# Storing the result's rows of a vision tower with GpSimd's indexed transfers in place of the sync engine's plain ones

**Profile.** One profiled execution on the slowest core, in us unless ns is written; L12 is line 12 of the kernel. 1 busy time (PEld: TensorE's weight loads), 2 busy tenths in 40 slices (PEclk: granted clock), 3 DMA queues, 4 the chain that ended last, 5 costly groups with the idle time before them and its releaser, 6 DMA issues. The chain is left out here.

```text
span 1882.5 us, 39406 instructions
## 1 busy us (share of the span) xinstructions
PE 1750.3 (93%) x14816; PEld 1466.5 (78%) x14816; DVE 1245.8 (66%) x2276; ACT 732.5 (39%) x1072; POOL 266.5 (14%) x176
## 2 busy tenths in 40 slices
PE   7989999999999679999978898986799999999998
PEld 6868888788888558888856666764688888888887
DVE  5636545654664777767675777777777767677766
ACT  4424434443443332222235676663222222222222
POOL 4040000000000120100132333332010010100100
PEclk9999999999999889999987999897899999999999
DMA  6210000000000100000000000001000000000002
GB/s 243 97 45 2 1 0 0 2 1 0 0 1 1 58 23 9 9 16 0 1 4 1 2 2 1 0 1 35 1 12 14 8 17 8 8 17 8 8 0 90
DMA packets 14526, 35.16 MB, mean 19 GB/s; under 512 B 2800, under 2 KB 8048, under 8 KB 13552
## 3 DMA queue, kind: packets, MB, share of 16 engines
q1 hardware_dynamic: 10560, 27.27, 4.3%
q0 software_dynamic: 1728, 6.29, 0.9%
q10 hardware_dynamic: 2160, 0.48, 0.2%
HBM read 29.84 MB, written 4.19 MB: 18 GB/s over the span
## 5 line engine op out<-in xcount | busy, mean ns | idle before, releaser
L99 PE MATMUL e_gu<-e_xt_hi,e_w_hi 128*128 (+1 forms) x768 | 305.5, 398 | 0.0
L99 PE MATMUL e_gu<-e_xt_hi,e_w_lo 128*128 (+1 forms) x768 | 305.2, 397 | 0.0
L690 DVE SCALAR_TENSOR_TENSOR h<-e_dn,e_comb,h 128x256 f32 (+1 forms) x736 | 304.3, 476 | 1.0 <-PE e_dn L99 0.9
L99 PE MATMUL e_gu<-e_xt_lo,e_w_hi 128*128 (+1 forms) x768 | 303.8, 396 | 0.0
L576 ACT CAST e_hid_hi<-e_hid 128x512 fp32r<-128x512 f32 x192 | 119.1, 620 | 323.6 <-DVE e_hid L702 323.6
L99 PE MATMUL e_dn<-e_w_hi,e_hid_hi 128*128 128x256 f32 x768 | 217.2, 283 | 14.0 <-DVE e_hid_lo L484 12.6
L99 PE MATMUL e_dn<-e_w_hi,e_hid_lo 128*128 128x256 f32 x768 | 218.3, 284 | 0.0
L99 PE MATMUL e_dn<-e_w_lo,e_hid_hi 128*128 128x256 f32 x768 | 218.0, 284 | 0.0
L573 ACT ACTIVATE e_gated<-e_gu 128x512 f32<-128x512 f32 x192 | 114.9, 598 | 263.6 <-PE e_gu L99 263.5
L484 DVE TENSOR_TENSOR e_hid_lo<-e_hid,e_hid_hi 128x512 fp32r<-128x512 f32 x184 | 127.4, 692 | 124.3 <-ACT e_hid_hi L576 124.2
L702 DVE TENSOR_TENSOR e_hid<-e_gated,e_gu 128x512 f32<-128x512 f32 x192 | 132.0, 688 | 107.5 <-PE e_gu L99 62.2
(11 more groups left out here) (228 smaller groups left out, 3447.5 us busy)
## 6 DMA issues: line engine op xcount, KB each, us to landing
pa_x<-in_x SPq DMA_DIRECT2D x7, 1536.0 KB, 6.4
e_w_in<-in_we SPq DMA_DIRECT2D x24, 384.0 KB, 3.0
w_qk_in<-in_wa POOLq DMA_DIRECT2D x8, 512.0 KB, 4.6
out_h<-h SPq DMA_DIRECT2D x8, 512.0 KB, 2.9
w_attention_in<-in_wa POOLq DMA_DIRECT2D x4, 512.0 KB, 4.3
pa_x<-in_x SPq DMA_DIRECT2D x6, 256.0 KB, 5.6
pa_w_in<-in_W SPq DMA_DIRECT2D x6, 128.0 KB, 5.2
pa_w_in<-in_W SPq DMA_DIRECT2D x1, 256.0 KB, 5.8
```

Source lines behind the costliest of these rows:

```text
L99: mm = eng.matmul(out, lhs[a], rhs[b], start=start and n == 0, stop=stop and n == len(terms) - 1)
L690: last = dve.scalar_tensor_tensor(row, p_dn[u][:, c, :], weight, row, ALU.mult, ALU.add)
```

**Timings so far.**

| what | value |
|---|---|
| times of three executions, us | 1885.39, 1885.13, 1883.64 |
| median, us | 1885.13 |
| span of the profiled execution, us | 1882.5 |
| TensorE matmul busy, share of the span | 1750.3 us, 93% |
| VectorE busy | 1245.8 us, 66% |
| ScalarE busy | 732.5 us, 39% |
| GpSimd busy | 266.5 us, 14% |
| GpSimd's transfers (queue q0): packets, MB | 1728, 6.29 |
| the stores of the result: issues, KB each, median us to landing | 8, 512.0, 2.9 |

**Computes.**

```python
h = _L0_tok_ref(x, ...)                              # patches to tokens
h = h + _L0_attn_ref(_layernorm(h), ...)
h = h + _L0_ffn_ref(_layernorm(h), ...)              # 8 experts
h = h + _L1_attn_ref(_layernorm(h), ...)
h = h + _L1_ffn_ref(_layernorm(h), ...)              # 16 experts
return h

def _L1_ffn_ref(x, ...):
    xf = x.reshape(-1, H)
    combine = _route(xf, router_weight, router_bias)  # 4 experts of each row, the others 0
    out = jnp.zeros_like(xf)
    for e in range(E):
        g = xf @ w_gate[e].T
        u = xf @ w_up[e].T
        y_e = jax.nn.silu(g) * u @ w_down[e].T
        out = out + combine[:, e:e + 1] * y_e
    return out.reshape(B, S, H)
```

**Change tried.** The result's rows are stored by GpSimd. A table in SBUF, `row_at`, holds for each block and partition the number of the row (128 times the block, plus the partition), written once by an `iota` in the last phase's preparation. After its last weight split GpSimd waits for each tile as the sync engine did, and then makes one indirect transfer for each of the tile's four blocks, 128 rows of 1 KB, whose destination rows are read from a column of the table. The sync engine's eight stores and its wait for them are gone; GpSimd waits for the 32 transfers.

```diff
+        if out is not None:
+            row_at, rows_ready = sb("row_at", [P, BLOCKS], mybir.dt.int32), sem("rows_ready")
...
         @block.sync
...
-            if out is not None:
-                for t in range(TILES):
-                    sp.wait_ge(added, (experts - 1) * TILES + t + 2)
-                    rows = slice(CH * t, CH * (t + 1))
-                    sp.dma_start(out[:, rows, :], core.h[:, rows, :]).then_inc(stored, 16)
-                sp.wait_ge(stored, 16 * TILES)
...
         @block.gpsimd
...
+            if out is not None:
+                pool.iota(row_at[:], [[P, BLOCKS]], base=0, channel_multiplier=1).then_inc(rows_ready, 1)
             pool.memset(b["restart"][:], 1.0).then_inc(added, 1)
...
+            if out is not None:
+                pool.wait_ge(rows_ready, 1)
+                for t in range(TILES):
+                    pool.wait_ge(added, (experts - 1) * TILES + t + 2)
+                    for block_at in range(CH * t, CH * (t + 1)):
+                        pool.indirect_dma_start(out=out, out_offset=bass.IndirectOffsetOnAxis(ap=row_at[:, block_at:block_at + 1], axis=0),
+                                                in_=core.h[:, block_at, :], in_offset=None,
+                                                bounds_check=TOKENS - 1, oob_is_err=True).then_inc(stored, 16)
+                pool.wait_ge(stored, 16 * BLOCKS)
...
-    build(nc, dram, out.rearrange("(b p) n -> p b n", p=P))
+    build(nc, dram, out)
```

**Outcome.** The kernel now needs 0.91% more time.

| | kernel before | changed kernel |
|---|---|---|
| median, us | 1884.64 (4 runs) | 1899.53 (4 runs) |
| lowest to highest, us | 1883.64 to 1885.39 | 1896.18 to 1906.47 |
| ratio, 95% interval | 1 | 1.0091 (1.0077 to 1.0105) |
| span of the profiled execution, us | 1882.5 | 1896.9 |
| GpSimd busy, us | 266.5 | 297.1 |

The account below looks back on a forecast made before the run. TensorE sets the pace until GpSimd's stores fall behind: 32 issues of 1.2 us from 1852.0 us end at 1890.4, a 2.5 us landing ends the span near 1893, a time of 1895.6. Predicted 1895 us, range 1887.5 to 1907.

Parts of the forecast that it names:

- Only the last store was on the path, and GpSimd would replace it by a chain of issues: At the span's end, one 0.37 us store issue and its landing give way to four successive GpSimd issues and a landing.
- GpSimd is idle there and the iota costs nothing: GpSimd is 0.00 us busy from 1848 to 1880 us; the iota, long before the stores, should cost nothing.
- An indexed issue costs twice a plain one, 1.2 us in the sum: Each indexed store issue takes 1.0 to 1.3 us, against 0.57 plain and 0.97 left by tiles, so GpSimd falls behind.
- The issues start at 1852.0 us, right where the sync engine's did: All 32 GpSimd issues run back to back from 1852.0 us, ending at 1890.4 us at 1.2 us each.
- A landing of 2.5 us behind the last issue: After the last GpSimd issue ends at 1890.4 us, its data takes about 2.5 us to land.
- With the landing the span ends: The last landing, about 2.5 us after 1890.4 us, ends the span near 1893 us; nothing is added after it.
- the predicted 1892.9: Span end near 1893 us: issues end at 1890.4 us, then a landing of about 2.5 us.
- The way in which it would not have been slower: Indexed issues cost hardly over 0.57 us, GpSimd keeps up, time 1887.4 us; chance of within 0.2% 0.14.

**Why the prediction was right, and where its terms were off.**

**The main cause of the loss is that GpSimd makes indexed issues more slowly than their data arrives.** One takes 0.98 us with a gap of 0.30 us behind it, on average 1.34 us over the 32, while VectorE finishes four blocks' worth of rows every 3.9 us or 0.97 us a block. So GpSimd never waits after its first transfer, has 13 of 32 still to start when the result is complete, and starts the last one 15.75 us after that; before the change the last store started at once. The span had 3.3 us left behind the last addition before the change and 21.3 us after it. With the indices taken away and the 32 transfers left on GpSimd, an issue took 0.54 us, GpSimd waited about 2 us before every tile but the last, and the kernel was 0.23% slower than before, not 0.91%. With only the last tile's four transfers indexed it was 0.24% slower.

The steps of the prediction, one by one:

- *Only the last store was on the path, and GpSimd would replace it by a chain of issues.* Right. After VectorE's last addition the span had 3.3 us left before the change and 21.3 us after it.
- *GpSimd is idle there and the iota costs nothing.* Right. GpSimd had idled 37.7 us before its first transfer, and VectorE's busy time (1245.8 and 1245.9 us) and TensorE's (1750.3 and 1749.3 us) stayed what they were. The iota took 0.16 us, some 560 us before the stores.
- *An indexed issue costs twice a plain one, 1.2 us in the sum.* That it costs more than the tiles leave, so that a backlog builds up, was right. The size was short, and the reason given for it, 128 row numbers to read and to turn into addresses, was mostly wrong: with half the rows the issue fell by only 0.08 us, from 0.986 to 0.905. "Twice the plain price" came near by luck, as no row had an indexed issue. The operation itself, 0.98 us, was in reach, but the 0.30 us of gap behind each was not seen in plain transfers, which follow each other without one (four in 2.13 us), and six issues beside TensorE's and VectorE's work took 1.21 to 1.44 us. The mean of 1.34 us in place of 1.2 gives 4.5 us over 32.
- *The issues start at 1852.0 us, right where the sync engine's did.* The sync engine starts its last store 0.02 us behind the addition; GpSimd's first came 0.98 us behind it (first tile's addition ended at 1848.45, transfer at 1849.43). That is 0.95 us.
- *A landing of 2.5 us behind the last issue.* The time to landing counts from the start of the issue, so that only 2.4 - 1.0 = 1.4 us of it stands behind the issue's end; this term was 1.1 us too large.
- *With the landing the span ends.* This step was missing a term. GpSimd's queue then drained for 2.68 us, and the span ended 3.1 us after the landing.

The prediction had 13.8 us from the last addition to the end, and 13.8 + 4.5 + 0.95 - 1.1 + 3.1 = 21.3, which is what the trace has. These terms make the prediction 7.5 us short. That the time, 1895 us against 1899.53, is off by only 4.5 us is luck in part: the profiled execution reached the last addition 3.5 us sooner than the one before the change, so that its span of 1896.9 us is only 4.0 us above the predicted 1892.9. From span to time the prediction added 2.6 us, put down ahead of it to the host's start and end of the program; in the runs that have both, the time lies 1.7 to 2.3 us above its own span, and none shows what that consists of. The range held because it allowed for issues up to 1.5 us.

*The way in which it would not have been slower* was a price near the plain 0.57 us. With 32 plain transfers on GpSimd that case was made: an issue took 0.54 us and GpSimd kept up as stated, though four issues and the drain left the kernel 0.23% slower, with an interval of 0.07% to 0.38% on both sides of the 0.2% that the prediction named as the limit for "not slower".

What each kernel has after the last addition:

| kernel | last transfer starts after, us | drain, us | end of span after, us |
|---|---|---|---|
| before, sync engine, 8 plain | 0.0 | 0.007 (sync) | 3.3 |
| GpSimd, 8 plain | 0.3 | 0.71 | 4.8 |
| GpSimd, 32 plain | 2.1 | 2.68 | 7.4 |
| sync engine 7 plain, GpSimd 4 indexed for the last tile | 5.0 | 0.40 | 8.2 |
| GpSimd, 32 indexed, half the rows | 12.2 | 2.68 | 17.6 |
| changed kernel, 32 indexed | 15.75 | 2.68 | 21.3 |

The differences of the last column from 3.3 us (1.5, 4.1, 4.9, 14.3, 18.0) lie inside the intervals of all five ratios, which at 1885 us are -0.4 to 6.8, 1.3 to 7.2, 1.3 to 7.5, 8.9 to 17.0 and 14.5 to 19.8 us.

For the transfers that are issued plainly by GpSimd, the Trainium skill ("DMA: Bandwidth & Descriptors", Anatomy of one DMA — SWDGE (gpsimd) path) gives 2.0 us and the bytes at 436 GB/s; an estimate from it is 2.3 us for 128 KB and 3.2 us for 512 KB. The traces agree: from issue to landing it took 2.1 and 3.3 us. None of that is what made the kernel slow, as the landings overlap each other. The same page of the Trainium skill (Issuing engine by pattern) names the sync engine for simple stores, and here too the traces agree, as the eight plain stores had 3.3 us behind the last addition on that engine and 4.8 on GpSimd.

Six of the first seventeen indexed issues took 1.21 to 1.44 us, once a tile, and these 1.9 us in all are part of the 4.5. Two of GpSimd's rows, each with the row of VectorE's subtraction `e_hid_lo` that was running when the issue began, the first pair from the changed kernel and the second from the one that stores half the rows:

```profile
1859.06 1.44 POOL L543 DMA_INDIRECT out_h<-h,e_row_at  x1 [0.30 <-issue]
1858.95 0.69 DVE L486 TENSOR_TENSOR e_hid_lo<-e_hid,e_hid_hi 128x512 fp32r<-128x512 f32 x1 [0.69 <-ACT e_hid_hi L583]
...
1863.03 0.91 POOL L543 DMA_INDIRECT out_h<-h,e_row_at  x1 [0.30 <-issue]
1862.44 0.69 DVE L486 TENSOR_TENSOR e_hid_lo<-e_hid,e_hid_hi 128x512 fp32r<-128x512 f32 x1 [0.69 <-ACT e_hid_hi L583]
```

All six began with 0.35 to 0.58 us of such a subtraction left, and each was longer by that rest less about 0.1 us: 0.23 to 0.26 us longer with 0.35 to 0.38 left, 0.46 us with 0.58 left. With half the rows the two long ones (1.26 and 1.35 us) had 0.44 and 0.57 us left, and two that began with 0.1 us left kept 0.91 us. Of the 32 plain transfers four began inside such a subtraction, and none took over 0.61 us. So in these traces an indexed issue waits for VectorE's subtraction and a plain one doesn't; no run takes the subtraction away to prove it.

What stays open is why an indexed issue has a gap of 0.30 us behind it.

**What to carry to other kernels.**

A chain of transfers is hidden behind the work only as long as one issue takes less than the time in which its data arrives: compare issue plus gap with the producer's period for one transfer, and where it is longer, the whole surplus of all issues comes out behind the last result. For indexed transfers it is the number of transfers that counts and hardly the number of rows in each (0.905 us with 64 rows, 0.986 us with 128). And look beyond the last landing: a queue's own end belongs to the path if that queue finishes last.

**What was not expected of the hardware.**

GpSimd's drain at the end of the last phase grew with the number of transfers that it had issued in it, whatever their kind or size:

| transfers of GpSimd in the last phase | drain, us |
|---|---|
| 4 indexed, 128 rows | 0.395 |
| 8 plain, 512 KB | 0.712 |
| 32 plain, 128 KB | 2.677 |
| 32 indexed, 128 rows | 2.682 |
| 32 indexed, 64 rows | 2.682 |

That is about 0.08 us for each: (0.712 - 0.395)/4 = 0.079 and (2.682 - 0.395)/28 = 0.082. All transfers had landed before it began, so it isn't a wait for data; the sync engine's drain after eight stores took 0.007 us. The kernel before agrees as far as its rows can tell. There GpSimd's drains began while its last operation still ran. They ended 0.4 us behind that operation in the three phases in which GpSimd had made four loads (0.45 us in the first), and 0.1 us behind it in the two phases in which it had made none.
